# The first copied rotation filled straight from the projections' table in eight small copies

## The chip, the cores and the metric

The kernel runs on all 8 cores of one Trainium2 chip. The batch of 2048 rows is split over the cores, 256 rows each, and the cores do not talk to each other; the weights are the same on all of them. The metric is the device time in microseconds of the slowest core. Before the change it is 297.56 us, the median of 2 runs (297.51 to 297.62).

## The reference, cut to what matters

```python
x  = (emb - bn_mean) * rsqrt(bn_var + eps) * bn_weight + bn_bias     # (2048, 320)
V0 = x.reshape(B, 40, 8)                                              # 40 fields of 8 values
A  = relu(relu(V0.mean(-1) @ se_w1.T) @ se_w2.T)                      # one gate per field
Vse = V0 * A[:, :, None]
def bilinear(V):                       # all 780 pairs i < j
    t = einsum('bfe,de->bfd', V, w_bl)
    return t[:, PAIR_I] * V[:, PAIR_J]
h = concat([bilinear(Vse), bilinear(V0)]).reshape(B, 12480)
h = relu(h @ d_w1.T + d_b1)            # 12480 -> 1024, nearly all of the work
h = relu(h @ d_w2.T + d_b2)            # 1024 -> 512
out = sigmoid(h @ d_w3.T + d_b3)
```

Each feature of the wide layer is a product of one row of `t` (a projected field) and one row of `V` (a field as it is). Everything is float32; the wide products are computed from values that are split into a high and a low part.

## The kernel before, in words

Features lie on partitions, batch columns on the free axis. The 40 fields are five groups of 8 fields (64 rows). `v_tab` holds the normalized fields and `t_tab` their projections, in both of two phases (phase 0 without the gate, phase 1 with it). The table of tiles `TILES` has 98 tiles of 128 features. Most are "cross" tiles: rows of two groups of `t`, turned by `c` fields inside their group, times rows of two groups of `V` that are not turned. With `c` from 0 to 7 all pairs of fields of two groups come up. Rotation 0 reads `t_tab` itself, rotation 4 (the half turn) reads `half_turn`, which ScalarE writes, and the others (1, 2, 3, 5, 6, 7: the list `shifted`) read `left`, which DMA fills. "step" tiles pair fields within a group and read `within`, also filled by DMA. The order in phase 0 is tiles 0 to 4 (rotation 0), 5 to 9 (rotation 4), 10 ("four"), **11 to 15 (rotation 1, the first that reads `left`)**, 16 (the first step tile), 17 to 21 (rotation 2), 22 (step), and so on.

For each tile the work is:

- GpSimd loads the tile's weights `wraw` (128 x 1024, 512 KB) from HBM, up to six tiles ahead, each as soon as VectorE is through with an earlier tile (`w_lo`). The weights of tiles 0, 1 and 2 are loaded by SyncE.
- ScalarE rounds the weights to `whi` (`round_w`, L434) and the feature to `phi` (`round_feature`, L447).
- VectorE subtracts to get `wlo` (`split_w`, L599) and `plo` (`split_feature`, L613), and multiplies the next tile's feature `praw` (`product`, L595, or L575 in halves). In VectorE's program the order is `split_w(n)`, `split_feature(n)`, `product(n + 1)`.
- TensorE runs 12 matmuls of 512 columns: for each half of the batch columns two of `whi,phi` (L808), two of `wlo,phi` (L811), two of `whi,plo` (L814). It waits for `w_hi` and `p_hi` ahead of the tile, for `w_lo` ahead of L811 and for `p_lo` ahead of L814.

`whi`, `wlo`, `phi` and `plo` are rings of four, so ScalarE and VectorE run some tiles ahead of TensorE and wait for it through `tile_done` and `p_lo`.

How `left` is filled: a turned block is 64 rows that start `c * 8` rows into a group and come round to its beginning. `t_twice` therefore holds each of the groups 0 to 3 of `t` twice, one copy below the other, so that a turned block is 64 rows in one piece; `load_twice` (L315) makes it with four DMAs of 128 KB. `load_left` (L332) then cuts rotation `c` out of it with two DMAs of 128 KB. `left` has four slots, and the semaphore `left_in` of a slot counts 16 for each DMA. All these DMAs are issued by SyncE, in this order: the loads of the start, then the wait for `w_hi >= COPIES_AT`, `load_twice(0)`, the wait for all four of them, `load_left(0, 1)`, the eight DMAs for step tile 16 (56 and 8 rows each), `load_left(0, 2)` for tiles 17 on, and so on. `w_hi` counts the tiles whose weights ScalarE has rounded, tile 0 included, so that 4 stands for tile 3 and 3 for tile 2.

In the profile, SPq rows are DMAs that SyncE issues, and "landing" is when the last of their data is there.

Of the kernel before, what the change touches and what calls it, by code (L numbers as in the profile page):

```python
# [12 lines left out]
BATCH, FIELDS, EMB = 2048, 40, 8  # L13
# [4 lines left out]
HALF = P // 2  # L18
QUARTER = P // 4
NB = BATCH // CORES  # L20
# [75 lines left out]
LEFT_RING = 4  # L96
# [9 lines left out]
BN_ORDER = [0, 1, 2, 4, 3]  # L106
T_ORDER = [0, 1, 2]

COPIES_AT = 4


LEAD = 9
# [5 lines left out]
def build():  # L118
# [23 lines left out]
    def sb(name, shape, dt=f32):  # L142
        return ctx.enter_context(nc.sbuf_tensor(name, shape, dt))

    def sem(name):
        return ctx.enter_context(nc.semaphore(name))
# [8 lines left out]
    t_tab = sb("t_tab", [P, PHASES, NATURAL, NB])  # L155

    t_twice = sb("t_twice", [P, PHASES, 2, 2, NB])
    left = sb("left", [P, LEFT_RING, len(SHIFTED), NB])
# [74 lines left out]
    left_in = [sem(f"left_in{s}") for s in range(LEFT_RING)]  # L233
# [23 lines left out]
    rotations = list(crosses)  # L257
    shifted = [r for r in rotations if r[1] not in (0, HALF_TURN)]

    LEFT_DMAS = 2  # L260

    def within_dmas(tile):
        return 4 if tile[0] == "rest" else 8
# [1 line left out]
    def left_slot(ph, c):  # L265
        return shifted.index((ph, c)) % LEFT_RING

    def left_count(ph, c):
        at = shifted.index((ph, c))
        return 16 * LEFT_DMAS * (at // LEFT_RING + 1)  # L270

    def within_slot(n):
        return withins.index(n) % WITHIN_RING
# [8 lines left out]
    def operands(n):  # L282
        tile, rows = TILES[n], rows_of(n)
        if tile[0] == "cross":
            _, ph, c, j, blk = tile
            if n == 0:
                t = bank[:, SMALL, 0:NB]
            elif c == 0:
                t = t_tab[:, ph, 0 if j == 0 else 1, :]
            elif c == HALF_TURN:  # L290
                t = half_turn[:, ph, SHIFTED[j], :]
            else:
                t = left[:, left_slot(ph, c), SHIFTED[j], :]
            return t, v_tab[:, ph, blk, :]
        return within[0:rows, within_slot(n), 0, :], within[0:rows, within_slot(n), 1, :]

    def group_rows(tab, ph, g, r0, rows):
        p0 = g % 2 * HALF + r0
        return tab[p0:p0 + rows, ph, g // 2, :]

    with ctx, nc.Block() as block:

        @block.sync
        def _(sp):
# [7 lines left out]
            def load_twice(ph):  # L312
                for copy in range(2):
                    for odd in range(2):
                        sp.dma_start(t_twice[copy * HALF:(copy + 1) * HALF, ph, :, odd, :],  # L315
                                     t_tab[odd * HALF:(odd + 1) * HALF, ph, 0:2, :]).then_inc(twice_in[ph], 16)

            def keep_pace(n):
                if n > LEAD:
                    sp.wait_ge(products, n - LEAD)  # L320

            def load_left(ph, c):
                keep_pace(crosses[ph, c][0])
                slot, signal = left_slot(ph, c), left_in[left_slot(ph, c)]
                at = shifted.index((ph, c))
                if at >= LEFT_RING:

                    sp.wait_ge(products, crosses[shifted[at - LEFT_RING]][-1] + 1)

                turned = t_twice[c * EMB:c * EMB + HALF, ph].rearrange("p a b n -> p (a b) n")  # L330
                for h, groups in enumerate((slice(0, 4, 3), slice(1, 3))):
                    sp.dma_start(left[h * HALF:(h + 1) * HALF, slot, :, :], turned[:, groups, :]).then_inc(signal, 16)  # L332

            def load_within(n):
                keep_pace(n)
                slot, at, tile = within_slot(n), withins.index(n), TILES[n]
                signal = within_in[slot]
                if at >= WITHIN_RING:

                    sp.wait_ge(products, withins[at - WITHIN_RING] + 1)  # L340

                def move(side, p0, rows, ph, g, r0):
                    sp.dma_start(within[p0:p0 + rows, slot, side, :],
                                 group_rows((t_tab, v_tab)[side], ph, g, r0, rows)).then_inc(signal, 16)

                if tile[0] == "step":
                    straight = HALF - EMB * tile[1]
                    for h, (ph, g) in enumerate(tile[2]):
                        move(0, h * HALF, straight, ph, g, 0)
                        move(0, h * HALF + straight, HALF - straight, ph, g, 0)  # L350
                        move(1, h * HALF, straight, ph, g, HALF - straight)
                        move(1, h * HALF + straight, HALF - straight, ph, g, straight)
                else:
                    for ph in range(PHASES):
                        move(0, ph * QUARTER, QUARTER, ph, 4, 0)
                        move(1, ph * QUARTER, QUARTER, ph, 4, QUARTER)
# [16 lines left out]
            sp.wait_ge(t_ready, 2)  # L373

            sp.wait_ge(w_hi, COPIES_AT)
            load_twice(0)
            sp.wait_ge(twice_in[0], 64)
            load_left(0, 1)

            sp.wait_ge(t_ready, NATURAL)  # L380
            sp.wait_ge(v_ready[0], 1)
# [2 lines left out]
            for n, tile in enumerate(TILES):  # L384
# [3 lines left out]
                elif crosses[tile[1], tile[2]][0] == n:  # L388
                    _, ph, c, _, _ = tile
# [4 lines left out]
                    at = rotations.index((ph, c))  # L394
# [140 lines left out]
        def _(dve):  # L535
            def product(n):
                tile, rows = TILES[n], rows_of(n)
                if tile[0] == "cross":
                    _, ph, c, j, blk = tile
                    if n < 2:  # L540
                        dve.wait_ge(t_psum, n + 1)
                    elif c == 0:
                        if ph == 0:
                            dve.wait_ge(t_ready, 2)
                    elif c == HALF_TURN:
                        dve.wait_ge(half_turned, 8 * ph + (4 if j == 0 else 8))
                    else:
                        dve.wait_ge(left_in[left_slot(ph, c)], left_count(ph, c))
                    if ph == 0:
                        dve.wait_ge(v_ready[1 if n == 1 else blk], 1)  # L550
                    elif blk >= NATURAL:
                        dve.wait_ge(right_in, 64)
                elif tile[0] == "four":
                    dve.wait_ge(half_turned, 8 * tile[1] + 8)
                    if tile[1]:
                        dve.wait_ge(right_in, 64)
                else:
                    dve.wait_ge(within_in[within_slot(n)], within_count(n))
# [430 lines left out]
```

## Time and profile before

| | |
|---|---|
| median of 2 runs | 297.56 us (297.51 to 297.62) |
| the profiled execution, its own time | 299.34 us |
| its span, slowest core (core 1) | 297.8 us |
| spans of the eight cores | 293.1 to 297.8 us |
| TensorE busy, core 1 | 290.9 us (98%) |
| VectorE, ScalarE, GpSimd busy | 216.0, 156.5, 50.9 us |
| VectorE's wait for the first `left` block, core 1 | 3.9 us |
| 4 DMAs of `t_twice`, median from issue to landing (phase 0, core 1) | 9.8 us |

The time of an execution is the slowest core's span and 1.5 us around it (299.34 against 297.8). Busy shares are of the span. A row's idle time is that of its engine just before the instruction, with the instruction that ended it. TensorE's matmuls overlap, so that the distance from one start to the next says more than a duration: two matmuls of 512 columns start 0.45 us after the two before them when nothing is waited for.

### The profile page before, as it was taken

The page shows a single profiled execution, that of the slowest core. Times are in us where ns is not written, and L with a number is a line of the kernel's source. Part 1 is how long each engine was busy: PE and PEld are TensorE (multiplying, and loading weights), DVE is VectorE, ACT ScalarE, POOL GpSimd, SP SyncE. Part 2 cuts the span into 40 slices and gives each one's busy share as a digit, 9 for nine tenths or more (in the row PEclk, how much of TensorE's full clock was granted, in tenths as well). Part 3 has the DMA queues.
Part 4 walks back from the last instruction along what each step waited for, and adds up shares of the span by engine and source line. Part 5 has one row for each costly group of instructions (what it writes and reads, how often), then busy time and mean ns, then how long its engine had stood idle before and what let it go on. Part 6 is the DMA issues. An engine that isn't in the chain of part 4 may idle for free.

```text
span 297.8 us, 5215 instructions; the slowest of 8 cores (293.1 to 297.8 us)
## 1 busy us (share of the span) xinstructions
PE 290.9 (98%) x1295; PEld 236.2 (79%) x1295; DVE 216.0 (73%) x375; ACT 156.5 (53%) x244; POOL 50.9 (17%) x101
## 2 busy tenths in 40 slices
PE   7699999999999999999999999999999999999996
PEld 3368887888888888888888888888888888888885
DVE  4678848996777677678668677677699967776342
ACT  3579635465445544554775544544776565443110
POOL 0132202222112211221122211221222122100000
PEclk9889999999999999999999999999999999999999
DMA  5599987879899968997789888969686765600000
GB/s 125 193 273 329 297 225 210 236 262 316 241 252 307 284 206 261 319 282 229 220 239 274 252 240 252 278 223 296 186 249 214 237 209 189 212 1 1 2 0 0
DMA packets 26602, 64.21 MB, mean 216 GB/s; under 512 B 4167, under 2 KB 11598, under 8 KB 26574
## 3 DMA queue, kind: packets, MB, share of 16 engines
q0 software_dynamic: 13680, 49.81, 52.8%
q1 hardware_dynamic: 12750, 13.98, 17.4%
q8 instruction: 12, 0.20, 0.3%
q14 instruction: 16, 0.13, 0.2%
q10 hardware_dynamic: 144, 0.09, 0.1%
HBM read 55.34 MB, written 0.00 MB: 186 GB/s over the span
## 4 chain that ended last, share of the span: by engine, by line
PE 84%; DMA 11%; SPq 1%; DVE 1%; issue 1%; ACT 1%; DVEq 0%; ACTq 0%; POOLq 0%
PE bank L811 26%; PE bank L814 26%; PE bank L808 26%; DMA t_twice<-t_tab 5%; DMA wraw<-w 5%; DMA left<-t_twice 2%; PE bank L842 1%; PE bank L844 1%; PE bank L843 1%; SPq L315 1%; PE bank L833 1%; DVE wlo L599 0%; ACT whi L434 0%; PE bank L804 0%; PE bank L802 0%
## 5 line engine op out<-in xcount | busy, mean ns | idle before, releaser
L599 DVE TENSOR_TENSOR wlo<-wraw,whi 128x1024 fp32r<-128x1024 f32 x97 | 118.8, 1225 | 54.2 <-ACT whi L434 54.0
L434 ACT ACTIVATE whi<-wraw 128x1024 fp32r<-128x1024 f32 x97 | 102.7, 1059 | 93.5 <-PE bank L814 90.6
L808 PE MATMUL bank<-whi,phi 128*128 128x512 f32 x380 | 117.5, 390 | 0.0
L811 PE MATMUL bank<-wlo,phi 128*128 128x512 f32 x380 | 117.2, 389 | 0.3 <-DVE wlo L599 0.3
L814 PE MATMUL bank<-whi,plo 128*128 128x512 f32 x380 | 116.9, 389 | 0.0
L422 POOL DMA_DIRECT2D wraw<-w x95 | 50.3, 530 | 206.1 <-DVE wlo L599 194.7
L808 PEld LDWEIGHTS bank<-whi,phi 128*128 128x128 f32 x380 | 71.3, 188 | 15.8 <-issue 1.3
L811 PEld LDWEIGHTS bank<-wlo,phi 128*128 128x128 f32 x380 | 71.3, 188 | 15.6 <-issue 0.7
L814 PEld LDWEIGHTS bank<-whi,plo 128*128 128x128 f32 x380 | 71.3, 188 | 14.8
L447 ACT ACTIVATE phi<-praw 128x256 fp32r<-128x256 f32 (+1 forms) x98 | 39.6, 404 | 18.4 <-DVE praw L595 13.3
L613 DVE TENSOR_TENSOR plo<-praw,phi 128x256 fp32r<-128x256 f32 x97 | 40.6, 419 | 0.0
L595 DVE TENSOR_TENSOR praw<-left,v_tab 128x256 f32<-128x256 f32 x48 | 20.1, 419 | 3.9 <-DMA left<-t_twice 3.9
L575 DVE TENSOR_TENSOR praw<-left,v_tab 64x256 f32<-64x256 f32 x24 | 10.0, 416 | 0.2
L529 ACT ACTIVATE h1hi<-bank 128x512 fp32r<-128x512 f32 x4 | 2.2, 596 | 11.6 <-PE bank L833 11.6
L842 PE MATMUL bank<-w2hi,h1hi 128*128 128x256 f32 (+1 forms) x24 | 7.8, 324 | 0.0
L843 PE MATMUL bank<-w2lo,h1hi 128*128 128x256 f32 (+1 forms) x24 | 7.7, 319 | 0.0
L844 PE MATMUL bank<-w2hi,h1lo 128*128 128x256 f32 (+1 forms) x24 | 7.6, 318 | 0.0
L860 PE MATMUL bank<-idle 128*128 128x512 bf16 (+1 forms) x15 | 5.3, 536 | 1.9 <-DVE idle L637 1.9
L462 ACT ACTIVATE h<-t_tab 32x256 f32<-32x256 f32 x16 | 6.6, 416 | 0.4
L731 DVE SCALAR_TENSOR_TENSOR h1lo<-bank,h1hi 128x512 fp32r<-128x512 f32 x4 | 2.6, 686 | 5.7 <-ACT h1hi L529 5.7
L595 DVE TENSOR_TENSOR praw<-within 128x256 f32<-128x256 f32 (+1 forms) x16 | 6.7, 418 | 0.0
L860 PEld LDWEIGHTS bank<-idle 128*128 128x128 bf16 x15 | 1.9, 134 | 4.9 <-issue 4.6
(88 smaller groups left out, 96.5 us busy)
## 6 DMA issues: line engine op xcount, KB each, us to landing
wraw<-w POOLq DMA_DIRECT2D x95, 512.0 KB, 5.4
left<-t_twice SPq DMA_DIRECT2D x24, 128.0 KB, 5.1
w2raw<-w SPq DMA_DIRECT2D x8, 256.0 KB, 6.1
wraw<-w SPq DMA_DIRECT2D x2, 512.0 KB, 9.4
t_twice<-t_tab SPq DMA_DIRECT2D x8, 128.0 KB, 8.9
within<-t_tab SPq DMA_DIRECT2D x10, 56.0 KB
within<-v_tab SPq DMA_DIRECT2D x10, 56.0 KB
wraw<-w SPq DMA_DIRECT2D x2, 256.0 KB, 6.6
```

Source lines behind the costliest of these rows:

```text
L422: pool.dma_start(wraw[:, n % W_RAW, :], w1[n]).then_inc(w_in[n % W_RAW], 16)
L434: nc.scalar.activation(whi[:, n % W_RING, :], wraw[:, n % W_RAW, :], ACT.Copy).then_inc(w_hi, 1)
L447: nc.scalar.activation(phi[0:rows, n % P_RING, :], praw[0:rows, n % P_RING, :], ACT.Copy).then_inc(p_hi, 1)
L595: nc.vector.tensor_tensor(praw[0:rows, n % P_RING, :], a, b, ALU.mult).then_inc(products, 1)
L599: nc.vector.tensor_tensor(wlo[:, n % W_RING, :], wraw[:, n % W_RAW, :], whi[:, n % W_RING, :].bitcast(f32), ALU.subtract).then_inc(w_lo, 1)
L613: nc.vector.tensor_tensor(dst, praw[0:rows, slot, :], phi[0:rows, slot, :].bitcast(f32), ALU.subtract).then_inc(p_lo, 1)
L808: nc.tensor.matmul(h1_bank(bt, h), whole, w[0][h], start=False, stop=False)
L811: nc.tensor.matmul(h1_bank(bt, h), whole, w[1][h], start=False, stop=False)
L814: last = nc.tensor.matmul(h1_bank(bt, h), lo, w[0][h], start=False, stop=False)
L842: nc.tensor.matmul(dst, hi, w2hi[:, k, cols], start=k == 0 and not last_columns(bt, part), stop=False)
L843: nc.tensor.matmul(dst, hi, w2lo[:, k, cols], start=False, stop=False)
L844: last = nc.tensor.matmul(dst, lo, w2hi[:, k, cols], start=False, stop=k == KT2 - 1)
```

## The change

`COPIES_AT` becomes 3, so SyncE goes on to the copies after ScalarE has rounded the weights of tile 2, not those of tile 3. A new function `load_first_left` fills the `left` slot of rotation 1 from `t_tab` directly. Each of the four turned blocks is made of two copies, since a group stands in `t_tab` only once: 56 rows, and the 8 rows that come round. It stands ahead of `load_twice(0)`, and `load_left(0, 1)`, which stood behind the wait for `t_twice`, is gone. The count that VectorE waits for in that slot takes in eight DMAs for this rotation and two for each other.

```diff
-COPIES_AT = 4
+COPIES_AT = 3
...
-    LEFT_DMAS = 2
+    FIRST_COPIED = shifted[0]
+
+    def left_dmas(rotation):
+        return 8 if rotation == FIRST_COPIED else 2
...
     def left_count(ph, c):
         at = shifted.index((ph, c))
-        return 16 * LEFT_DMAS * (at // LEFT_RING + 1)
+        return 16 * sum(left_dmas(r) for r in shifted[at % LEFT_RING:at + 1:LEFT_RING])
...
+            def load_first_left():
+                ph, c = FIRST_COPIED
+                slot, signal = left_slot(ph, c), left_in[left_slot(ph, c)]
+                for h, g, j, n in ((0, 0, 0, 1), (1, 1, 0, 1), (1, 2, 1, 1), (0, 3, 1, 1)):
+                    for r0, src in ((0, group_rows(t_tab, ph, g, c * EMB, HALF - c * EMB)),
+                                    (HALF - c * EMB, group_rows(t_tab, ph, g, 0, c * EMB))):
+                        rows = src.shape[0]
+                        sp.dma_start(left[h * HALF + r0:h * HALF + r0 + rows, slot, j:j + n, :],
+                                     src.unsqueeze(1).to_broadcast([rows, n, NB])).then_inc(signal, 16)
...
             sp.wait_ge(w_hi, COPIES_AT)
+            load_first_left()
             load_twice(0)
             sp.wait_ge(twice_in[0], 64)
-            load_left(0, 1)
```

SyncE's queue around the change, before (the start's loads end with `se`; the first `within` DMAs are those of tile 16, the second `left` pair is rotation 2 for tile 17):

```order
L372 DMA se<-se_cols 5x384
L315 DMA t_twice<-t_tab 64x2x256 [waits t_ready,w_hi]
L315 DMA t_twice<-t_tab 64x2x256 x3
L332 DMA left<-t_twice 64x2x256 [waits twice_in0,products]
L332 DMA left<-t_twice 64x512
L343 DMA within<-t_tab 56x256 [waits t_ready,v_ready0,v_ready1,v_ready2,products]
L343 DMA within<-t_tab 8x256
```

and now:

```order
L386 DMA se<-se_cols 5x384
L333 DMA left<-t_tab 56x256 [waits t_ready,w_hi]
L333 DMA left<-t_tab 8x256
L333 DMA left<-t_tab 56x256
L333 DMA left<-t_tab 8x256
L333 DMA left<-t_tab 56x256
L333 DMA left<-t_tab 8x256
L333 DMA left<-t_tab 56x256
L333 DMA left<-t_tab 8x256
L319 DMA t_twice<-t_tab 64x2x256 x4
L357 DMA within<-t_tab 56x256 [waits twice_in0,t_ready,v_ready0,v_ready1,v_ready2,products]
```

The block for rotation 1 no longer stands behind a wait for `t_twice`; `t_twice` stands behind eight copies more, and the wait for it now holds up the `within` DMAs of tile 16 and all behind them. The instructions of the other engines are the same, in the same order.

## Rows read from the trace of the kernel before

**Rows 1.** The page, core 1: busy time (1), DMA queues (3: packets, MB, share).
```profile
PE 290.9 (98%) x1295; PEld 236.2 (79%) x1295; DVE 216.0 (73%) x375; ACT 156.5 (53%) x244; POOL 50.9 (17%) x101
...
q1 hardware_dynamic: 12750, 13.98, 17.4%
```

**Rows 2.** Spans of the cores and their mean granted TensorE clock.
```profile
core 0: 293.1 us, clock 1.000
core 1: 297.8 us, clock 0.994
...
core 3: 296.0 us, clock 0.999
core 4: 294.2 us, clock 1.000
```

**Rows 3.** Waits of core 3, VectorE (to 60 us), TensorE: total, times, longest.
```profile
DVE praw L595 <- DMA left<-t_twice: 3.1, 1, 3.1
...
PE bank L811 <- DVE wlo L599: 1.0, 1, 1.0
```

**Rows 4.** Timeline, TensorE of core 3, tiles 10 and 11: start, us, engine, line.
```profile
41.34 0.61 PE L814 MATMUL bank<-whi,plo 128*128 128x512 f32 x2
42.05 0.70 PE L808 MATMUL bank<-whi,phi 128*128 128x512 f32 x2
43.76 0.70 PE L811 MATMUL bank<-wlo,phi 128*128 128x512 f32 x2 [1.01 <-DVE wlo L599]
```

**Rows 5.** Timeline, TensorE of core 1, tile 11.
```profile
44.66 0.61 PE L808 MATMUL bank<-whi,phi 128*128 128x512 f32 x2
45.62 0.70 PE L811 MATMUL bank<-wlo,phi 128*128 128x512 f32 x2 [0.34 <-DVE wlo L599]
```

**Rows 6.** Chain that ended last, core 3, 8 to 50 us: start, us, what.
```profile
11.22 5.84 DMA wraw<-w
...
18.29 0.71 SPq L315
...
20.43 13.39 DMA t_twice<-t_tab
...
34.63 6.05 DMA left<-t_twice
```

**Rows 7.** Timelines of core 3: `whi` of tile 2, `wlo` of tile 3, its L811.
```profile
13.49 1.05 ACT L434 ACTIVATE whi<-wraw 128x1024 fp32r<-128x1024 f32 x1
...
18.31 1.22 DVE L599 TENSOR_TENSOR wlo<-wraw,whi 128x1024 fp32r<-128x1024 f32 x1 [1.77 <-ACT whi L434]
...
20.48 0.62 PE L811 MATMUL bank<-wlo,phi 128*128 128x512 f32 x2
```

**Rows 8.** Stretches of core 3, then core 1: busy, PEclk, DMA share, GB/s.
```profile
12.00:16.00 4.00, 3.94 (x17) 2.34 (x16) 3.58 (x6) 3.34 (x8) 1.45 (x3) 1.00 0.50 183
16.00:20.00 4.00, 4.00 (x18) 2.73 (x17) 2.23 (x5) 2.78 (x5) 1.05 (x2) 1.00 1.00 315
...
12.00:16.00 4.00, 4.00 (x13) 2.08 (x12) 3.92 (x10) 3.85 (x7) 1.86 (x4) 0.63 0.44 141
```

**Rows 9.** DMA view of core 3, 15 to 40 us: queue 1, weight loads.
```profile
q1 hardware_dynamic: 942, 0.90, 12.3%
...
wraw<-w POOLq DMA_DIRECT2D x11, 512.0 KB, 7.6
```

**Rows 10.** Core 3: SyncE's timeline, VectorE's timeline, then the landings of `left`.
```profile
35.53 1.62 SPq L343 DMA_DIRECT2D within<-t_tab  x2
...
41.76 1.33 SPq L332 DMA_DIRECT2D left<-t_twice  x2
...
53.87 0.42 DVE L595 TENSOR_TENSOR praw<-within 128x256 f32<-128x256 f32 x1
...
56.34 0.42 DVE L595 TENSOR_TENSOR praw<-left,v_tab 128x256 f32<-128x256 f32 x1
...
DMA to landing us min/median/max: 2.5/5.2/7.1
```

## Prediction

> **What bounds the kernel now.** I read the page first [rows 1]: TensorE is busy 98% of core 1's span, the other engines 73% at most. So time can only come from where TensorE waits or runs at a lower clock, and from the slowest core. The spans of the cores come next [rows 2]: 293.1 to 297.8 us for the same program, so 4.7 us lie in things that differ from core to core. The waits of core 3 [rows 3] name one: VectorE sits 3.1 us for the first `left` block, and TensorE 1.0 us for `wlo` behind it. TensorE's timeline of that core gives its full price [rows 4]. Two matmuls follow two others after 0.45 us when nothing is late. From L814 of tile 10 to L808 of tile 11 it takes 0.71 (0.26 lost: the feature of tile 11 comes late), from there to L811 1.71 (1.26 lost: `wlo` of tile 11 stands behind the same wait in VectorE's program). That is **1.5 us** on core 3. On core 1 the second step takes 0.96, so 0.5 us is lost [rows 5]; core 4's waits have no such line at all.
>
> The chain of core 3 says why the block is late [rows 6]: the weights of tile 3 land at 17.06, ScalarE rounds them, `t_twice` is issued from 18.29 on, its last DMA lands 13.39 us after 20.43, only then `left` is issued, and the second of its DMAs takes 6.05 and lands at 40.68. VectorE would have taken it 3.1 us sooner, at 37.6.
>
> **Which core stands for the timed runs.** The profiled execution took 299.34 us for a span of 297.8, so 1.5 us lie around it. The median of 297.56 then stands for a slowest span of 296.0, which is core 3's [rows 2]. Core 1 is a worse case than the median: the 12 to 16 us stretch has its clock at 0.63 of full on average [rows 8], a part of it at 1.2 GHz in place of 2.4, which is 4 x 0.37 = 1.5 us of full clock. Against its own execution the change would take core 1 from 297.8 to 297.3, so 299.34 to 298.8, and the median shown is 1.8 below that execution. I forecast the median by core 3.
>
> **The change part by part.**
>
> *The block for rotation 1.* The condition is met when `whi` of tile 2 ends, at 13.49 + 1.05 = 14.54 on core 3 [rows 7], 3.7 us before the 18.29 at which SyncE went on before. Eight issues at 0.71 each (three of `t_twice` lie between 18.29 and 20.43) take 5.7 us: the last starts at 19.6. Landing of such a copy in this crowd isn't in the trace; the bounds are the fastest `left` DMA, 2.5 us [rows 10], and the slowest `t_twice`, 13.39 us [rows 6]. So the block is there between 22.1 and 33.0. I take 6 us, as for the DMA of the same block before: 25.6. Even the upper end is 4.6 us ahead of 37.6. VectorE's wait of 3.1 us goes, `wlo` of tile 11 would let L811 start at 43.76 - 3.1 = 40.7, and TensorE gets there by itself at 42.05 - 0.26 + 0.45 = 42.2. The whole 1.5 us of core 3 goes, and 0.5 of core 1. TensorE's later work moves up by that, since nothing behind it waits in the list.
>
> *`load_left(0, 1)` gone.* It took 256 KB at 34 to 41 us, while weight loads ran that nobody waited for. Zero.
>
> *`t_twice` later.* It is issued from 20.2, not 18.29, since eight issues now stand ahead: 2 us later. With the same landing it is there at 35.8, and at the pace of the queue, 512 KB in the 15.5 us from 18.29 to 33.82 [rows 6], 768 KB from 14.6 take 23.3 us: 37.9 at worst. What is queued behind its wait are the `within` copies of tile 16 and `left` for tile 17. Before, the first went out at 35.53, the latter at 41.76 [rows 10]. The wait for `left` and its issue (1.6 us) between them is gone, but I don't count it. Two us later, the last `within` is out before 43.8 and lands by 50.9 (7.1 is the slowest of `left`); VectorE wants it at 53.87 - 1.5 = 52.4. `left` for tile 17 goes out by 45.1 and lands by 52.2; wanted at 56.34 - 1.5 = 54.8. Zero, with 1.5 us to spare in the worse of the two; at the slow pace 0.5 us would be missing in VectorE, and some of that would be hidden by TensorE's backlog.
>
> *The copies beside the weights of tile 3.* These land at 17.06 on core 3 and are tight: `wlo` of tile 3 ends at 19.53, its L811 starts at 20.48, 0.95 us of cover [rows 7]. In the 2.5 us from 14.54 to 17.06 four copies are issued, 128 KB. SyncE's queue needs 0.174 x 297.8 x 16 / 12750 = 65 ns for a packet [rows 1]; 128 packets over 16 engines are 0.5 us. In 12 to 16 us the DMA engines are only 0.50 busy, from 16 on they are full [rows 8]. So the weights come 0 to 0.5 us late, under the cover of 0.95: zero. All eight copies are 1.0 us of the engines, spread over 5.7 us. If the cover were gone the stall would fall on TensorE one for one.
>
> *Small copies.* In 15 to 40 us the 942 packets of SyncE's queue, among them the first 56-row and 8-row `within` copies, took 12.3% of the engines' time [rows 9], 0.123 x 25 x 16 / 942 = 52 ns each: a packet of a small copy holds an engine no longer than any other of that queue. I take that.
> The Trainium skill, "DMA: Bandwidth & Descriptors", section "Rules for kernel authors", speaks against this part: many small transfers should be made one large one, since under 64 KB one pays mostly overhead, and its section "Latency and other measured facts" has some 2 us of fixed cost for a DMA. Were that cost time of the engines, four copies ahead of the weights of tile 3 would hold them up 8 us, 7 more than the cover, and the sum would be about 303.
>
> **The sum.** Core 3: 296.0 - 1.5 = 294.5; core 4, which gains nothing, ends at 294.2, so the floor is close under it. With 1.5 around it: 296.0. The core that is slowest in the timed runs need not have all of core 3's stall; between its 1.5 and core 1's 0.5 I take 1.3, as I expect it nearer to core 3, whose span it has: **296.3 us**.
>
> **The rivals.**
>
> 1. *The slowest core is slow by its start, not by this wait.* Core 4 ends at 294.2 with no such wait, core 1 at 297.8 with only 0.5 of it. For it: in core 1 most of the lag is made before 16 us [rows 8]. Against it: 296.0 is just what core 3 reaches with the wait. Time: 297.56 less 0 to 0.5, so 297.1 to 297.6.
> 2. *The weights of tile 3 come too late: slower.* The copies now run beside them. Weight loads beside `t_twice` take 7.6 us [rows 9], those of tile 3 took 5.84 [rows 6]; 1.8 us more leaves 0.8 us of stall after the cover, 297.1, still no loss. It turns into a loss at 0.95 + 1.3 = 2.25 us of lateness. Late by 3.5 it stalls 2.5, and a stall as long may drop the clock as it did on core 1 (1.5 us more): 296.3 + 4.0 = 300.3. The end is 13.39 for the load, as for `t_twice`: 7.5 late, 6.6 of stall, 302.9. Against it: the idle half of the engines up to 16 us, and 65 ns a packet. The skill's rule on small transfers, named above, would be this case.
> 3. *The wait moves to tile 16 or 17*, `t_twice` being later than 37.9. If by 2 us more, VectorE misses 2.5, and TensorE about as much as here (3.1 there made 1.5) or less: 0.5 to 1.2 comes back, 296.8 to 297.5.
> 4. *It doesn't do what it says:* the last small copy lands after 40.7, 21 us from issue. Then 297.6. Nothing in the trace is that slow.
>
> **Chances.** Forecast (295.5 to 296.9) 0.59; rival 1 0.20; rival 2 0.12; rival 3 0.06; rival 4 0.03. The range goes down to 295.4, a little under core 4's 294.2 + 1.5 (core 0 with 293.1 shows that lower spans exist), and up to 297.9, which takes in rivals 1, 3, 4 and the mild end of rival 2; about 0.15 is left out. About 2% either way is what a measurement can tell from no change, and that is 6 us: faster than 291.6 isn't in any case, slower than 303.5 only beyond the end of rival 2. Faster 0.01, within 0.98, slower 0.01.
>
> **What would show it.** Right: no wait of VectorE on `left` near tile 11 on any core, TensorE's starts 0.45 us apart from tile 10 to 12, SyncE's first copy some 3.7 us earlier against ScalarE, spans of cores 0 and 4 as before and of cores like 3 down by up to 1.5. Wrong: an idle TensorE ahead of tile 3 or a long wait of ScalarE for its weights (rival 2), a wait of VectorE on `within` or `left` near 50 us (rival 3), or the spread of the cores unchanged (rival 1).

## The result, and the profile after

The changed kernel takes **296.02 us**, the median of 16 runs (295.67 to 296.32). The kernel before, in 15 runs, takes 297.77 (296.46 to 300.57). The ratio is 0.9933, 95% interval 0.9912 to 0.9954: 1.4 to 2.6 us faster, clear of the noise and within 2%. (Medians, ranges and counts are of all executions; the ratios leave out those in which the cores of a die ran at a lower clock, up to 340 us, and those more than 1.5% above the fastest of their kernel.) The forecast was 296.3 with a range of 295.4 to 297.9. The 1.3 us of gain were somewhat too few, and the runs of before are spread over 4.1 us where those of the change lie within 0.65. Both need an explanation.

The spans of the cores after (slowest and fastest, and core 3, which stood for the timed runs):

```profile
core 0: 293.4 us, clock 0.999
...
core 2: 294.5 us, clock 1.000
core 3: 294.1 us, clock 1.000
```

All eight lie within 1.1 us, where they lay within 4.7 [rows 2]. VectorE's waits of core 3 from 20 to 60 us are now the following two, and `left` is not among them [rows 3]:

```profile
DVE v_tab L646 <- PE bank L774: 2.7, 1, 2.7
DVE wlo L613 <- ACT whi L448: 2.0, 4, 0.7
```

TensorE of the same core at tile 11 (L822, L825, L828 are L808, L811, L814 of before), to be held against [rows 4]:

```profile
41.12 0.61 PE L828 MATMUL bank<-whi,plo 128*128 128x512 f32 x2
41.58 0.62 PE L822 MATMUL bank<-whi,phi 128*128 128x512 f32 x2
42.03 0.62 PE L825 MATMUL bank<-wlo,phi 128*128 128x512 f32 x2
```

The starts are 0.45 us apart. The 0.26 and 1.26 us lost there before are gone. SyncE's queue on core 3:

```profile
14.11 6.46 SPq L333 DMA_DIRECT2D left<-t_tab  x8
20.62 2.94 SPq L319 DMA_DIRECT2D t_twice<-t_tab  x4
37.23 1.60 SPq L357 DMA_DIRECT2D within<-t_tab  x2
...
43.43 1.34 SPq L346 DMA_DIRECT2D left<-t_twice  x2
```

The first copy goes out at 14.11, not 18.29 [rows 6]. `t_twice` is issued 2.3 us later than before. The `within` copies, which now stand right behind the wait for it, start at 37.23 (35.53 before [rows 10]), and `left` for tile 17 goes out 1.7 us later.

The one core on which something is left is core 2, the slowest, at tile 3 (ScalarE's `whi`, then TensorE):

```profile
18.06 1.06 ACT L448 ACTIVATE whi<-wraw 128x1024 fp32r<-128x1024 f32 x1 [3.02 <-DMA wraw<-w]
...
19.62 0.66 PE L822 MATMUL bank<-whi,phi 128*128 128x512 f32 x2
20.59 0.71 PE L825 MATMUL bank<-wlo,phi 128*128 128x512 f32 x2 [0.31 <-DVE wlo L613]
```

Its weights of tile 3 came late and it lost 0.97 - 0.45 = 0.5 us. Whether the copies beside them did that is a question for the experiments.

### The profile page after: what moved, and what is told of

Read it like the earlier page. It is cut to its first block, busy times and chain, and to the rows that moved or that the text cites. A ratio compares the mean times of both kernels' runs of the same rounds, so it can differ in the third digit from the quotient of the medians.

```text
span 294.5 us, 5220 instructions; the slowest of 8 cores (293.4 to 294.5 us)
## 1 busy us (share of the span) xinstructions
PE 289.6 (98%) x1295; PEld 235.5 (80%) x1295; DVE 216.1 (73%) x375; ACT 156.4 (53%) x244; POOL 51.0 (17%) x101
## 3 DMA queue, kind: packets, MB, share of 16 engines
q0 software_dynamic: 13680, 49.81, 53.0%
## 4 chain that ended last, share of the span: by engine, by line
PE 94%; DMA 2%; DVE 1%; ACT 1%; issue 1%; DVEq 0%; ACTq 0%; POOLq 0%
PE bank L825 29%; PE bank L828 29%; PE bank L822 29%; DMA wraw<-w 2%; PE bank L874 2%; PE bank L856 1%; PE bank L858 1%; PE bank L857 1%; PE bank L847 1%; DVE wlo L613 0%; ACT whi L448 0%; PE bank L817 0%; PE bank L816 0%; PE bank L818 0%; PE bank L812 0%
## 5 line engine op out<-in xcount | busy, mean ns | idle before, releaser
L825 PE MATMUL bank<-wlo,phi 128*128 128x512 f32 x380 | 117.2, 390 | 0.3 <-DVE wlo L613 0.3
L822 PE MATMUL bank<-whi,phi 128*128 128x512 f32 x380 | 117.3, 390 | 0.0
L828 PE MATMUL bank<-whi,plo 128*128 128x512 f32 x380 | 117.0, 389 | 0.0
L825 PEld LDWEIGHTS bank<-wlo,phi 128*128 128x128 f32 x380 | 71.2, 188 | 15.8 <-issue 1.0
L822 PEld LDWEIGHTS bank<-whi,phi 128*128 128x128 f32 x380 | 71.0, 188 | 15.5 <-issue 1.0
L828 PEld LDWEIGHTS bank<-whi,plo 128*128 128x128 f32 x380 | 71.3, 188 | 14.9
```

Of the source, the lines that this page charges most:

```text
L822: nc.tensor.matmul(h1_bank(bt, h), whole, w[0][h], start=False, stop=False)
L825: nc.tensor.matmul(h1_bank(bt, h), whole, w[1][h], start=False, stop=False)
L828: last = nc.tensor.matmul(h1_bank(bt, h), lo, w[0][h], start=False, stop=False)
```

## The experiments

Theory: TensorE's stall at tile 11 is all that the change removes. Rivals: the earlier start alone or the copies alone do it; the difference is luck of the start; small copies have a price on the DMA engines; the late `t_twice` moves the wait.

**1. The changed kernel again**, beside the three that follow.

> The changed kernel itself once more, beside the kernels of this batch. My theory (the gain is TensorE's stall at tile 11, gone because the first left block is there in time): 296.0 us, 1.3 to 2.0 below the kernel before, cores between 293.4 and 294.6. Rival (the difference of the medians is luck of the start, some cores late in the runs of before): within 0.5 of the kernel before here.

Measured: 296.16; the kernel before in this batch 298.89 (26 runs), ratio 0.9925 (0.9897 to 0.9952). The changed kernel is where it was, the one before is slower than in the first comparison. The batches of this section ran on three chips (this one on chip 3, the batch of experiment 5 on chip 4, that of 6 to 9 on chip 15), so kernels are compared within a batch. Luck of the start is out: it would have to strike the kernel before in both comparisons and spare the change in both.

**2. The earlier start alone.**

```diff
-COPIES_AT = 4
+COPIES_AT = 3
```

> The kernel before with COPIES_AT = 3 alone: t_twice and then the first left block by the old way, 3.7 us sooner. The first left block landed 3.1 to 3.9 us too late before. Rival A (the earlier start alone does it): VectorE's wait on left falls from 3.1 to about 0 and the time to 296.0 to 296.4. My theory (both parts are needed, since from 16 us on the DMA engines are full and t_twice lands when they get free, hardly sooner): the wait falls by 1 to 2 us to some 1.5, most of TensorE's stall of 1.5 us goes with it on some cores, 296.8. If it falls by 0, 297.6.

Measured: 295.96, ratio 0.9922 (0.9892 to 0.9952), the same as the whole change. SyncE's queue on core 3, which was 18.29 for `t_twice` and 33.94 for `left` before:

```profile
13.82 4.06 SPq L315 DMA_DIRECT2D t_twice<-t_tab  x4
28.40 1.28 SPq L332 DMA_DIRECT2D left<-t_twice  x2
```

`t_twice` is issued 4.5 us sooner and is there 5.5 us sooner (`left` starts when it has landed). No core waits for `left`. My theory of this run was wrong in that it had `t_twice` land when the engines get free: the rival was right. But the margin is small. On core 7 `left` was issued only at 31.03, and VectorE took the block at 38.49:

```profile
31.03 1.28 SPq L332 DMA_DIRECT2D left<-t_twice  x2
...
38.49 0.42 DVE L595 TENSOR_TENSOR praw<-left,v_tab 128x256 f32<-128x256 f32 x1
```

The second of these DMAs starts at 31.7, so a landing 7 us later would have been late, and `left` DMAs took up to 7.1 us before [rows 10]; here the slower of the two took 5.8. One of the 12 executions took 297.85 us: its core 6 had a span of 296.3 and a mean granted clock of 0.994. It was not profiled, so whether the wait came back there is open.

**3. The eight direct copies alone**, at the old place.

```diff
-COPIES_AT = 3
+COPIES_AT = 4
```

(against the changed kernel)

> The changed kernel with COPIES_AT = 4: the eight direct copies, started as late as before (18.3 us on core 3). By my theory the eight copies land some 6 to 8 us behind the last issue at 24.0, so at 30 to 32, before 37.6: no wait of VectorE, 296.0, and the weights of tile 3 land as before (the stall of 0.3 us at tile 3 that core 2 shows with the change is not there). Price to look for: t_twice is issued from 24, lands at 38 to 40, and left for tile 17 lands at 54 to 56, where VectorE wants it at 54.5: a wait of up to 1.5 us there. Rival A (the earlier start is what counts): 297.5.

Measured: 296.04, ratio 0.9924 (0.9898 to 0.9949). No wait at tile 11. So **either half of the change is enough**, and together they give no more than each. The price that was looked for is there on core 0, where the copies were issued late: SyncE's queue, then VectorE at tile 16.

```profile
25.80 2.72 SPq L319 DMA_DIRECT2D t_twice<-t_tab  x4
42.49 1.60 SPq L357 DMA_DIRECT2D within<-t_tab  x2
...
53.85 0.43 DVE L609 TENSOR_TENSOR praw<-within 128x256 f32<-128x256 f32 x1 [1.43 <-DMA within<-v_tab]
```

VectorE waited 1.43 us and TensorE lost nothing at tile 16.

**4. The wait taken away and nothing else.**

```diff
-            elif c == HALF_TURN:
+            elif c == HALF_TURN or (ph, c) == (0, 1):
```

(in the kernel before, at the three places where a product chooses its left side and its wait. Tiles 11 to 15 then read `half_turn`, which holds another rotation, so five tiles of features are wrong; the DMAs and the number and shape of the instructions are those of the kernel before.)

> The kernel before, all DMAs as they were, but tiles 11 to 15 take their left side from half_turn, which is there long before (so these five tiles have wrong features). It takes the wait for the first left block away and nothing else: its time is the price of the wait. My theory: 296.0 us, the same as the changed kernel within 0.3. If it is clearly below the changed kernel, the change pays something for its copies beside the early weight loads (0.3 at the most, as core 2 shows); if above, the earlier or lighter traffic helps elsewhere.

Measured: 296.25 (295.93 to 296.5), ratio 0.9922 (0.9895 to 0.9949). With every DMA as before and only the wait gone, the time is that of the changed kernel, and so is the spread. The wait is the whole gain, and the spread of before is the wait's too. This kernel has no early copies, and yet core 0 has what core 2 had above:

```profile
18.37 1.06 ACT L434 ACTIVATE whi<-wraw 128x1024 fp32r<-128x1024 f32 x1 [3.12 <-DMA wraw<-w]
...
19.88 0.70 PE L808 MATMUL bank<-whi,phi 128*128 128x512 f32 x2
20.91 0.70 PE L811 MATMUL bank<-wlo,phi 128*128 128x512 f32 x2 [0.32 <-DVE wlo L599]
```

So late weights of tile 3 come without the copies beside them, and the 0.5 us of core 2 can't be put down to the change. A small price of the earlier start isn't ruled out: at tile 3 one core lost 0.7 us here and one 0.7 in experiment 3, where the copies start late, and one lost 1.1 us in experiment 2 and one 0.9 in experiment 9, where they start early.

**5. A batch at a lower clock.** Four kernels were run together: the kernel before with `COPIES_AT = 5`, the changed kernel with `COPIES_AT = 5`, sixteen copies in place of eight, and `t_twice` ahead of the eight copies (edits of the last two below).

> The kernel before with COPIES_AT = 5: its copies start one tile later (2.3 to 2.8 us). My theory, by which the wait for the first left block turns into TensorE's stall one for one past some 1.6 to 2 us of cover (core 4 waited 2.0 and lost nothing, core 3 waited 3.1 and lost 1.5): VectorE's wait grows by 2.5 on each core, to 4.5 to 6, TensorE's stall to 3 to 4, and the time to 299.5 to 301. Rival (t_twice lands when the crowd of weight loads thins out, whenever it is issued): wait and time as before, 297.6.

> The changed kernel with COPIES_AT = 5, so that t_twice and all behind it come another 2.3 us later than with 4. This makes the rival of the prediction in which the wait moves to tile 16. With 4 one core already showed 1.4 us of wait on within and lost nothing. My theory: waits of 1.5 to 4 us of VectorE on within or left near 52 to 55 us on most cores, TensorE's stall 0 to 1.5 us, 296.0 to 297.5; no wait at tile 11, since the eight copies, issued by 26.5, land by 37. Rival (nothing behind t_twice is ever close): 296.0 and no wait.

> The changed kernel with each of the eight copies cut in two by columns: sixteen copies of 28 and 4 KB, the same bytes in packets of 512 bytes. It doubles what is peculiar to small copies. SyncE's issues take 11.4 us, not 5.7, so t_twice comes 5.7 us later, about as late as in the run before this one. My theory (a small copy costs an issue slot of 0.7 us and little of the DMA engines): weights of tile 3 as before (landing 14.4 to 18.3), no wait at tile 11, small waits on within at tile 16, 296.0 to 296.8. Rival (each small copy holds the engines for something like 2 us, as the page on DMA would allow): tile 3 stalls by several us on all cores, 299 or more.

> The changed kernel with t_twice ahead of the eight copies, both from COPIES_AT = 3. The copies no longer wait for t_twice to land, only for its four issues (2.8 us): they go out from 17.4 to 23, behind 512 KB in the same queue. My theory: the first left block is there by 30 to 34, no wait, 296.0 to 296.3; t_twice lands at 28 to 31 as in the kernel with the earlier start alone, and the within copies go out some 6 us sooner than with the change. Rival (the eight copies help by being ahead of t_twice): they land at 38 or later and VectorE waits 0 to 2 us, 296.3 to 297.

Measured: 314.89, 314.03, 314.5, 314.26, and 314.38 for the kernel before: ratios 1.0007 (0.9992 to 1.0022), 1.0 (0.9975 to 1.0026), 0.9997 (0.9974 to 1.002), 0.9998 (0.9979 to 1.0016). All kernels of the batch, on all cores, ran at a mean granted clock of 0.91 to 0.94 (lower still in two executions of 337 us), so the expected times could not come, and are neither met nor refuted. The waits came out smaller than expected too: 2.7 to 4.8 us for `left` in the kernel before with `COPIES_AT = 5` (4.5 to 6 expected), and none for `left` or `within` in the three changed kernels (1.5 to 4 expected of the first of them). What the batch shows instead is the other side of the stall. This is core 2 of the first of them: the stretch from 20 to 40 us, VectorE's wait, and TensorE's starts around tile 11.

```profile
20.00:40.00 20.00, 20.00 (x79) 16.63 (x78) 14.11 (x25) 13.74 (x24) 3.70 (x7) 0.83 1.01 307
...
DVE praw L595 <- DMA left<-t_twice: 4.8, 1, 4.8
...
41.76 0.69 PE L808 MATMUL bank<-whi,phi 128*128 128x512 f32 x2
42.28 0.69 PE L811 MATMUL bank<-wlo,phi 128*128 128x512 f32 x2
42.81 0.70 PE L814 MATMUL bank<-whi,plo 128*128 128x512 f32 x2
```

With the clock at 0.83 from 20 to 40 us TensorE comes to tile 11 later. VectorE waits 4.8 us, longer than on any core of the kernel before (3.9 at most, on core 1), and TensorE's starts stay 0.52 us apart: it loses nothing. Here TensorE is slower, and its backlog covers the wait; no core of this kernel lost more than 0.4 us at tile 11. The changed kernel itself wasn't in this batch; four kernels that span both its halves and their undoing took the same time.

**6. The kernel before with its copies a tile later, at full clock.**

```diff
-COPIES_AT = 4
+COPIES_AT = 5
```

> The kernel before with COPIES_AT = 5 again, since in the batch before this one every core's clock was at 0.92 to 0.94 for all kernels, and all took 314 us. There VectorE waited 2.7 to 4.8 us for left and TensorE lost at most 0.4. At full clock TensorE is at tile 11 earlier. My theory: the block lands at 39.3 to 42 as there, TensorE wants wlo of tile 11 at 41 to 42.5, so the stall is 1 to 3 us on every core and the time 298 to 299.5, a little above the kernel before and with less spread than it, since no core has the block early. Rival (time as before, a step of COPIES_AT changes nothing): 297.6.

Measured: 300.4 (298.07 to 302.74); the kernel before in this batch 299.42 (296.82 to 301.01); ratio 1.0037 (0.9992 to 1.0081). The median lies above the 298 to 299.5 expected, and the spread is no smaller than that of the kernel before, where less was expected. Against the kernel before it can't be told apart; against the three others of the batch, below, it is 4 us slower. VectorE's wait for `left` has grown, from 0.4 to 3.9 us on the cores before to 3.0 to 5.0. The slower end has a mechanism that I had not put into the sum for this place. Core 7, its span, TensorE from tile 10 on, and two stretches whose third number from the end is the granted clock:

```profile
core 7: 299.9 us, clock 0.994
...
41.41 0.61 PE L814 MATMUL bank<-whi,plo 128*128 128x512 f32 x2
44.43 0.70 PE L808 MATMUL bank<-whi,phi 128*128 128x512 f32 x2 [2.41 <-ACT phi L447]
46.15 0.70 PE L811 MATMUL bank<-wlo,phi 128*128 128x512 f32 x2 [1.02 <-DVE wlo L599]
46.69 0.77 PE L814 MATMUL bank<-whi,plo 128*128 128x512 f32 x2
47.25 1.05 PE L808 MATMUL bank<-whi,phi 128*128 128x512 f32 x2
48.11 1.05 PE L811 MATMUL bank<-wlo,phi 128*128 128x512 f32 x2
...
49.81 0.91 PE L808 MATMUL bank<-whi,phi 128*128 128x512 f32 x2
50.56 0.62 PE L811 MATMUL bank<-wlo,phi 128*128 128x512 f32 x2
...
44.00:48.00 4.00, 2.55 (x8) 1.86 (x9) 3.94 (x7) 2.42 (x4) 0.53 (x1) 0.88 0.29 75
48.00:52.00 4.00, 4.00 (x14) 3.15 (x14) 2.70 (x6) 2.69 (x5) 1.06 (x2) 0.70 0.93 287
```

The stall takes 3.02 + 1.72 - 2 x 0.45 = 3.8 us. Then the starts are 0.86 us apart up to 49.81, nearly double the 0.45 of full clock, so the lower level (1.2 GHz) of the two: from 46.69 to 50.56 five steps take 3.87 us in place of 2.27, **1.6 us more**. The granted clock of the stretches, 0.88 and 0.70, says the same: 4 x (0.12 + 0.30) = 1.7 us of full clock. Cores 0, 1 and 4 do the same (clock 0.993 to 0.994), having lost 2.0 to 2.5 us in the stall. Core 5, with L814 at 40.68, lost 1.52 + 1.71 - 0.9 = 2.3 us and kept its clock, and cores 2, 3 and 6 lost less and kept theirs:

```profile
42.20 0.70 PE L808 MATMUL bank<-whi,phi 128*128 128x512 f32 x2 [0.90 <-ACT phi L447]
43.91 0.70 PE L811 MATMUL bank<-wlo,phi 128*128 128x512 f32 x2 [1.02 <-DVE wlo L599]
```

The second step costs 1.71 to 1.72 us on cores 7 and 5 as on core 3 before [rows 4]: once the feature of tile 11 is late, two small subtractions and `wlo` stand between it and L811 in VectorE's program. So a late block first costs up to 1.3 us at L811 (0.5 on cores 1 and 6 before, 1.3 on core 2); once the feature holds up L808 too, the excess comes on top; and of the five cores here that lost 2.0 us or more in the stall, four lost some 1.6 more by the clock.

**7. The changed kernel with its copies three tiles later.**

```diff
-COPIES_AT = 3
+COPIES_AT = 6
```

> The changed kernel with COPIES_AT = 6: the eight copies from 23.3 us on, t_twice from 29. It is where the change should break by both of its ends. My theory: the first left block lands at 33 to 37, edge of the need, no loss; t_twice at 40 to 44, within out by 50, wait of VectorE on within of tile 16 of 1 to 4 us and TensorE's stall there 0 to 2 us: 296.0 to 298. Rival (late issue is made good by the thinner crowd of weight loads, so that nothing waits): 296.0 with no wait on any core.

Measured: 296.19 (4 runs, 295.95 to 298.32), ratio 0.9891 (0.9831 to 0.9951). Core 4 shows both ends giving way by a little, SyncE's queue and then VectorE's waits:

```profile
23.16 6.57 SPq L333 DMA_DIRECT2D left<-t_tab  x8
...
43.89 1.60 SPq L357 DMA_DIRECT2D within<-t_tab  x2
...
DVE praw L609 <- DMA left<-t_twice: 0.9, 1, 0.9
DVE praw L609 <- DMA left<-t_tab: 0.7, 1, 0.7
```

In the profiled execution the direct copies could be issued 9 us later than the change issues them and cost nothing. One core (3) waited for `within`, 1.3 us, as the theory had it; TensorE lost nothing at tiles 11 to 17 on any core. Three of the four executions took the low end of what was expected. The fourth took 298.32, with core 1 at 296.7 us and full clock: some 2.5 us lost on one core, in an execution without a profile, so where is not known. It fits a wait come back at one of the two ends, and it says that this place is not safe.

**8. Sixteen copies of half the columns.**

```diff
-        return 8 if rotation == FIRST_COPIED else 2
+        return 16 if rotation == FIRST_COPIED else 2
...
+                        for cols in (slice(0, P), slice(P, NB)):
+                            sp.dma_start(left[h * HALF + r0:h * HALF + r0 + rows, slot, j, cols], src[:, cols]).then_inc(signal, 16)
```

> Sixteen copies of half the columns in place of eight, again, for its time at full clock. In the batch at lower clock its weights of tile 3 landed at 14.5 to 16.8 and VectorE waited nowhere. My theory (a small copy costs an issue slot and no more): 296.0, as the changed kernel. Rival (small copies hold the engines): 297 or more, with a stall at tile 3.

Measured: 296.46 (4 runs, 295.88 to 297.7), ratio 0.9877 (0.9816 to 0.9939); the profiled execution is the slowest of the four. No core stalled by more than 0.5 us at tile 3, so twice the number of small copies holds up the weights no more than none do. What it costs is SyncE's time. Core 5, SyncE, VectorE at tiles 16 and 17, TensorE at tile 16:

```profile
core 5: 296.2 us, clock 1.000
...
14.46 12.40 SPq L334 DMA_DIRECT2D left<-t_tab  x16
26.90 3.54 SPq L319 DMA_DIRECT2D t_twice<-t_tab  x4
44.45 3.63 SPq L357 DMA_DIRECT2D within<-t_tab  x2
...
54.62 0.43 DVE L609 TENSOR_TENSOR praw<-within 128x256 f32<-128x256 f32 x1 [2.48 <-DMA within<-v_tab]
58.98 0.42 DVE L609 TENSOR_TENSOR praw<-left,v_tab 128x256 f32<-128x256 f32 x1 [1.80 <-DMA left<-t_twice]
...
55.76 0.70 PE L822 MATMUL bank<-whi,phi 128*128 128x512 f32 x2
56.99 0.70 PE L825 MATMUL bank<-wlo,phi 128*128 128x512 f32 x2 [0.53 <-DVE wlo L613]
```

This is rival 3 of the prediction, made real: `t_twice` lands after 44, VectorE waits for `within` and `left`, and TensorE loses 1.23 - 0.45 = 0.8 us at tile 16 and as much at tile 17. Core 4 (295.7) loses 1.3 us at tile 16; these two cores end last of the eight. The issue time is not all of it: in experiment 7, core 4 issued `t_twice` later still, at 29.77, had the `within` copies out at 43.89 and lost nothing, so how long `t_twice` takes to land under the weight loads counts too.

**9. `t_twice` ahead of the eight copies.**

```diff
-            load_first_left()
             load_twice(0)
+            load_first_left()
```

> t_twice ahead of the eight copies, both from COPIES_AT = 3, again, for its time at full clock. My theory: 296.0, no wait anywhere, the first left block before 34 and t_twice at 27 to 30, since all that the change has to do is to have the block there before VectorE wants it at 35 to 38.8, and that is done. Rival (the order matters): 296.3 to 297 with a wait at tile 11.

Measured: 296.46 (295.83 to 296.75), ratio 0.9881 (0.983 to 0.9932). On core 3 the `within` copies go out at 28.32, 9 us sooner than with the change, and VectorE waits for neither `left` nor `within` on any core:

```profile
17.03 6.22 SPq L333 DMA_DIRECT2D left<-t_tab  x8
28.32 1.47 SPq L357 DMA_DIRECT2D within<-t_tab  x2
```

By its margins it is the most comfortable order, and by its time it is no better: with four runs and 296.46 against 296.02 to 296.16 for the change, on other chips, nothing can be told. No kernel tried is clearly faster than the change; at full clock all but the kernel before with `COPIES_AT = 5` end where the kernel without the wait ends, within 0.5 us.

## Why the prediction was right or wrong, point by point

- **What bounds it, and the 1.5 us of core 3.** Right, and experiment 4 shows that it is the whole of it: with the wait alone taken away the time is that of the change. Core 1 went from 297.8 to 294.2 us, not to the 297.3 reckoned, since its slow start (TensorE idle between 8 and 12 us, half clock from 12 to 16) did not come again; that is no part of the gain.
- **The block in time.** Right. That each half of the change suffices was not foreseen: the block needed to come 3 to 4 us sooner, and the earlier condition alone gives 5.5 on core 3.
- **Eight issues of 0.71 us.** Mis-sized: they took 6.46 us, 0.81 each. Since the first went out at 14.11 and not at 14.54, `t_twice` came only 0.4 us later than reckoned, at no cost.
- **`t_twice` later.** I had 35.8, and 37.9 at the pace of the queue. The `within` copies behind it started at 37.23 on core 3, near the slow end. The bound on `left` for tile 17 was too low: I took 7.1 us for the slowest landing, and with the change the second of the two DMAs of this block, issued at 44.2, took 8.3, the longest in the view of `left` on core 3:

```profile
DMA to landing us min/median/max: 3.3/4.7/8.3
```

  VectorE took that block at 54.48 on core 3, against 54.8 forecast, without a wait. The block was there at 44.2 + 8.3 = 52.5, so the cover was 2 us, and experiments 3 and 8 show what uses it up.
- **Copies beside the weights of tile 3.** Right at zero. Core 3 rounded them from 16.64 on (17.15 before). The late ones, on core 2, also come without the copies.
- **Small copies.** I took the rows' 52 to 65 ns a packet over the rule. Experiment 8 bears that out for the DMA engines: no stall of several us. What small copies did cost is the time of the queue that issues them: sixteen took SyncE 12.40 us for the bytes that two DMAs issued in 1.3 us before, and TensorE lost 0.8 us twice behind that, at tiles 16 and 17 of one core. The Trainium skill ("DMA: Bandwidth & Descriptors", "Rules for kernel authors") has transfers under 64 KB as mostly overhead. In this case the 0.8 us of issue for each agrees with that; the weights of tile 3, late by no more than without the copies, show no such overhead on the DMA engines.
- **The size of the gain, 1.3 us.** The term that was mis-sized. Measured were 1.75 us by the medians and a ratio that makes 2.0, and ratios that make 2.2 to 2.3 in the next batch. I took the stall of the slowest core as between 0.5 and 1.5. The slowest of eight cores is, in most runs, one that is worse off than core 3 of the one profiled execution. Experiment 6 shows what such a core loses: 2 to 4 us in the stall and, on four of five such cores, 1.6 us more at half clock. I had read a half clock on core 1 [rows 8] but put it into the loss of a rival at tile 3 only, not into the kernel before at tile 11. That the longest runs of the kernel before (up to 300.57) had this drop at tile 11 fits its size, but no profile of that kernel shows it there. The granted clocks of the timed executions bear it out: on chips 3 and 15, 18 of 39 executions of the kernel before had a core with a mean of 0.989 to 0.994, nearly always with a span of 297.6 us or more (the ten on chip 3 took 299.1 to 301.9 us); in 57 executions of the changed kernel, its variants and the kernel without the wait there is none, and the earlier start alone has one in 12. So these drops come with the wait; the one known not to is that of core 1 of the profiled execution before, at its start [rows 8].
- **The time itself, 296.3 against 296.02.** It is closer than the gain, and for a reason that was only half in the sum: once the wait is gone every core ends at 293.4 to 294.5, where the sum had put core 3 (294.5) and the floor of core 4 (294.2). How much the slowest core had lost before drops out. The 0.3 us too much are the 0.2 held back from core 3's 1.5 and a rest of 0.1. That core 3, with its 296.0, stood for the median of two runs was in part luck: with 15 runs, and in the two later comparisons, the kernel before took 297.77, 298.89 and 299.42.
- **Rival 1** (slow by the start) is wrong: all cores are within 1.1 us once the wait is gone. **Rival 2** did not occur: the 0.5 us of core 2 at tile 3 is of the size seen without the copies. **Rival 3** occurs with 6 us more of delay, not with the change; **rival 4** is out.

## What to carry to other kernels

A late copy that held VectorE up for 3 to 5 us cost TensorE nothing (4.8 us at the lower clock), 0.5 us (3.9, core 1 before), 1.5 us (3.1, core 3 before) or 5.4 us (4.7, core 7 of experiment 6), depending on the backlog in front of it, on what is queued behind the waiting instruction, and on the clock afterwards; read it on every core, and expect the slowest core of a timed run to be worse than that of one profile. When a copy is late, first ask for the condition it waits on: here moving that by one tile did as much as a new way of copying, though with the smaller margin. Many small copies were paid for here in issue slots of their queue, and by what was queued behind them.

## What the runs showed of the hardware that I had not expected

- The half clock followed a stall in the middle of dense work: after losing 2.0 to 3.8 us TensorE stepped at 0.86 us in place of 0.45 for some 3 us, on four cores of eight, and one core that lost 2.3 us did not. On core 1 of the kernel before, idle times of 0.41 and 1.91 us came ahead of the 0.63 of 12 to 16 us [rows 8]:

```profile
8.98 0.70 PE L769 MATMUL bank<-whi,phi 128*128 128x512 f32 x2 [0.41 <-ACT phi L447]
11.59 0.70 PE L769 MATMUL bank<-whi,phi 128*128 128x512 f32 x2 [1.91 <-ACT whi L439]
```

- In one batch, on chip 4, every kernel ran at a mean granted clock of 0.91 to 0.94 and took 314 us (0.83 from 20 to 40 us). The kernel before with `COPIES_AT = 5`, 4 us slower than the variants of the change in the batch at full clock, took the same time as variants of the change here: the slower TensorE reached the late tile later, as core 2 shows in experiment 5.
- A load queue that is full does not make the landing of other copies independent of when they are issued: `t_twice`, issued 4.5 us sooner, landed 5.5 us sooner (core 3, experiment 2).
